# Causal mask inside the score product, biases as TensorE products, and normalising moved to ScalarE in a transformer layer

## The edit

The mask of the first pass goes into the product itself. The 13 spare rows of each head's 32 partitions hold powers of two: in `kpad` one fixed strip of 128 keys, repeated for every block, and in the token tile a fixed table for the queries. The turned queries are kept twice: `qtd` with the table, for the diagonal blocks, and `qta` (and `qtb`) with the table multiplied by zero. The key transfers now write 19 of 32 rows.

The biases of q, k, v and of the output projection are split into three bf16 rows, and a product of a matrix of ones by them opens each accumulation. `Wo` and `bo` are centred at the start, so that y has no mean to subtract, and x1 = y * rstd + x is one VectorE step into the tile of the residual. Normalising x, x1 and the output is a ScalarE activation with scale and bias; GpSimd makes the bias (-mean * rstd) in a further small step. ScalarE copies V and y from PSUM. The lists of steps of all engines are different ones.

```diff
+ROWS = 3
+MAX_ROWS = 3
+MASK_ROWS = HR - HD - MAX_ROWS
+MASK_KEYS = 3
...
+def mask_tables():
+    r, n = np.arange(GH * MASK_ROWS)[:, None], np.arange(P)[None, :]
+    q, k = np.clip(n - MASK_KEYS * r, -1, MASK_KEYS - 1), n - MASK_KEYS * r
+    left = np.where(q < MASK_KEYS - 1, np.float32(2.0) ** (-44.0 * q - 6.0), 0.0)
+    right = np.where((k >= 0) & (k < MASK_KEYS), -np.float32(2.0) ** (44.0 * np.clip(k, 0, MASK_KEYS - 1)), 0.0)
...
-        x1 = sb("x1", [P, NT, D])
+        x1 = x_res
...
                     for h in range(GH):
-                        sp.dma_start(kpad[HR * h:HR * h + HR, g, h, :],
-                                     ktall[HR * g:HR * g + HR, :]).then_inc(kpad_in[g], 16)
+                        sp.dma_start(kpad[HR * h:HR * h + HR - MASK_ROWS, g, h, :],
+                                     ktall[HR * g:HR * g + HR - MASK_ROWS, :]).then_inc(kpad_in[g], 16)
...
# TensorE
+                nc.tensor.matmul(psA[:, 1 + t % 2, 0:NQKV], ones_rows[:], bias_rows[:, QKV], start=True, stop=False)
                 for k in range(KT):
                     mm = nc.tensor.matmul(psA[:, 1 + t % 2, 0:NQKV], xnT[:, t % 2, k * P:(k + 1) * P],
-                                          wqkv[:, k, :], start=(k == 0), stop=(k == KT - 1))
+                                          wqkv[:, k, :], start=False, stop=(k == KT - 1))
...
-                mm = nc.tensor.matmul(psA[:, bank, :], qta[:, g % 2, qi * P:(qi + 1) * P],
-                                      kpad[:, g, :, j * P:(j + 1) * P], start=True, stop=(j < qi))
-                if j == qi:
-                    mm = nc.tensor.matmul(psA[:, bank, :].rearrange("p (h k) -> p h k", h=GH), identb[:],
-                                          maskb[:].rearrange("p (a k) -> p a k", a=1).to_broadcast([P, GH, P]),
-                                          start=False, stop=True)
+                turned = qtd if j == qi else qta
+                mm = nc.tensor.matmul(psA[:, bank, :], turned[:, g % 2, qi * P:(qi + 1) * P],
+                                      kpad[:, g, :, j * P:(j + 1) * P], start=True, stop=True)
...
+                nc.tensor.matmul(psX[:, 0:D], ones_rows[:], bias_rows[:, BO], start=True, stop=False)
                 for k in range(KT):
                     mm = nc.tensor.matmul(psX[:, 0:D], onT[:, k, t * P:(t + 1) * P],
-                                          wo[:, k, :], start=(k == 0), stop=(k == KT - 1))
+                                          wo[:, k, :], start=False, stop=(k == KT - 1))
...
# ScalarE
             def queries(b, g, src):
...
-                nc.scalar.activation(qta[:, g % 2, :], src.bitcast(BF16), copy).then_inc(qta_ready, 1)
+                nc.scalar.activation(qtd[:, g % 2, :], src.bitcast(BF16), copy).then_inc(qtd_ready, 1)
+                nc.scalar.activation(qta[:, g % 2, :], src.bitcast(BF16), ACT.Identity,
+                                     scale=not_mask).then_inc(qta_ready, 1)
...
+            def norm_x(b, t):
+                act.wait_ge(ln1_shift, b * NT + (t + 1))
+                if t == 0:
+                    act.wait_ge(xnT_mm, FROM + b * NT)
+                nc.scalar.activation(xn[:, t, :], x_pre[:, t, :], ACT.Identity, bias=sh1[:, t:t + 1],
+                                     scale=rt1[:, t:t + 1]).then_inc(xn_ready, 1)
+            def keep_v(b, t, before=None):
+                act.wait_ge(rope_done, b * NT + (t + 1))
...
+                nc.scalar.activation(vones[:, t, :, 0:HD], psA[:, 1 + t % 2, NQK:NQKV].rearrange("p (g d) -> p g d", g=NG),
+                                     copy).then_inc(v_ready, 1)
+            def keep_y(b, t):
+                act.wait_ge(wo_mm, FROM + b * NT + (t + 1))
+                act.wait_ge(x1_ready, FROM + b * NT + max(0, t - 1))
+                nc.scalar.activation(y[:, t % 2, :], psX[:, 0:D], copy).then_inc(y_ready, 1)
+            def scaled(b, t):
+                act.wait_ge(x1_shift, b * NT + (t + 1))
...
+                nc.scalar.activation(xs[:, t % 2, :], x1[:, t, :], ACT.Identity, bias=sh3[:, t:t + 1],
+                                     scale=rt3[:, t:t + 1]).then_inc(xs_ready, 1)
+            def finish(b, t):
+                act.wait_ge(f_shift, b * NT + (t + 1))
...
+                nc.scalar.activation(z2[:, t % 2, :], down_bank(t)[:, 0:D], ACT.Identity, bias=sh4[:, t:t + 1],
+                                     scale=rt4[:, t:t + 1]).then_inc(z2_ready, 1)
...
+            def set_keys(g):
+                nc.scalar.activation(kpad[:, g, :, :].rearrange("p h (n k) -> p (h n) k", k=P),
+                                     mask[:, 0:P].rearrange("p (a k) -> p a k", a=1).to_broadcast(
+                                         [P, GH * NT, P]), copy).then_inc(kpad_zero, 1)
...
# VectorE
-                nc.vector.tensor_tensor(qk[:, t % 2, :], psA[:, 1 + t % 2, 0:NQK], bqkv[:, 0:NQK],
-                                        ALU.add).then_inc(qk_ready, 1)
...
-                                        qk[:, t % 2, :].rearrange("p (a h d) -> p a h d", a=1, d=HD).to_broadcast(
+                                        psA[:, 1 + t % 2, 0:NQK].rearrange("p (a h d) -> p a h d", a=1, d=HD).to_broadcast(
...
             def add_x(b, t):
...
-                nc.vector.tensor_tensor(x1[:, t, :], z[:, t % 2, :], x_res[:, t, :], ALU.add).then_inc(x1_ready, 1)
+                nc.vector.scalar_tensor_tensor(out=x1[:, t, :], in0=y[:, t % 2, :], scalar=rt2[:, t:t + 1],
+                                               in1=x_res[:, t, :], op0=ALU.mult, op1=ALU.add).then_inc(x1_ready, 1)
...
-            def times_wo(b, t):       # y = psX + bo
-            def residual(b, t):       # z = (y - mean) * rstd
-            def norm_x(b, t):         # xn
-            def scaled(b, t):         # xs
-            def finish(b, t):         # z2
...
# GpSimd
+            def shift(n, t, sh, rt, mv, rstd_done, shift_done):
+                pool.wait_ge(rstd_done, n)
+                past_waits(pool)
+                nc.gpsimd.tensor_scalar(sh[:, t:t + 1], rt[:, t:t + 1], mv[:, t, 0:1], -1.0, ALU.mult,
+                                        ALU.mult).then_inc(shift_done, 1)
```

More of the change, by code:

```diff
@@ new lines @@
+    "ssmsmssmsvvsmmstssmmmssvsmsmssmssssmvmsmssmmssmvvsmssmmQmmvssmsmmvssmmssmstsmmssmsvvvsssmmmsssqmsssv"
+    "vmssmmsssvmmmtssmmssvsmbmmsssvsssmmmsssbmmsssmvvmsssmmvmmsssmmvsmmssmmsvsmmssmtsmssvsssEvsqEsssPsEss"
+    "PEssssvvvsssPsEPvEPsssEPEsssPssPssssvvvKttsssbvswsMsMwsMswssswsssMMsvvsssTvsssMMTvsssMMssTssMsMTvvvM"
+    "GtMObGOwMGMwOwGwTMOGOMTGMMTOMTMMGOGOGOddMMGOMdGMMOGMOMMdMMdMMdMMddN"), FIRST_STEPS)
+TENSOR_WHOLE = ordered((
+    "mmsssmmmsQsmsmssmsmsvmmmssvmsssmmsssmsmvvmssmmsmstssmmssmvmsssmmsmsvsmsmssmmsmsvmmssmvmsssmvvsssqmss"
+    "mmvsssmmvssmmmsssmvssmmsstmmsssvssmmmsssvvssmmmssvsmQmssmmvmmssmsmtssmmssmsmsvsmsmmssvvsssmmmssqvsss"
+    "mmmsssvvmsmmstsmssmvsssmmmbsssvssmmsssmmbssmmvvsmmmsssvsmmsmssmvmmssmstmssmmsmsvmmsssvEsssvsssEPssqs"
+    "EPEvvvsssPEsssPEssPEsssPssEPssPsssvvsvvsKtssstvbMMwssMwMssswssMswsssvvsMsMTssvMssTsvsssMMTsvsssMTvMM"
+    "vGtOGbOwMMwMGwOwGMMTOGOTGMTOTMMGOGOGOMMGMOddMGOMGOMMdMMdMMdMMdMMddN"), STEPS)
@@ L150 @@
+TENSOR_LAST = ordered((
+    "msmsmssmsmsmsmsQssmsmssmsmssvmmmsssmvmmsssmmsvvsmmmsstsmssmmvmmmsssmvmmmsssmvmmssmmssmsvvsssvsmssqss"
+    "mmmvvssmmmssmtsssmsmmsvsssmmsQssmmssssmmvsmmvmmssmvsmmssmtssmmsvsssmmmsvmssmmsmsvvsmssmmssvssqmmmsss"
+    "vssmsssmmmvvmssstmmmssvsssmmmssvsssmmsssbmvssmmmssvssmmbsssmmmvsmmssvmsssmmtssmmsmsvvsssvsssqsssvsss"
+    "sssvvsssvsssssstsssvvvssstssbsswsswsswssswssvssvssTsvTssvTsssvsTssvssGvvOtGObGwOwwwGTOGOTTGTOGOGOGOd"
+    "dGOGOGOdddddd"), STEPS)
 SCALAR_START = ordered((
-    "EEEEPPEEPEEPPPKWWWWWWq"), START_STEPS, SCALAR_STEPS)
+    "EPEPPEVeEVeVEEVEVEVPPVVKWWWWWWq"), START_STEPS, SCALAR_STEPS)
@@ L172 @@
 VECTOR_WHOLE = ordered((
[L173 to L176, removed]
+    "mmmmmmmmmmmmmmmmmmmmmmmmAAmmmtmmmAmmmmmmnimmmmmmmmmAmmmmmmtnmmmmAmmAmmmmmmmmmmmmtnmmmimmmmmmmmmtmmnB"
+    "mmmmmmmmmmmmmmmmmmmmmmmmmtinAABPPRRPRPRPRPPRRPRtntnMMyZMayxZyZaXMaxyXZMxMMXlaMxXlMlMMltnMMggMyMZyMZa"
@@ L182 @@
+    "DdD"), STEPS)
 GPSIMD_START = ordered((
@@ L231, in build @@
         nidenth = sb("nidenth", [P, P], F16)
-        maskb = sb("maskb", [P, P], BF16)
+        mask = sb("mask", [P, P + GH * MASK_ROWS + 1])
+        not_mask = mask[:, P + GH * MASK_ROWS:]
         ones = sb("ones", [P, P])
@@ L237, in build @@
         wo = sb("wo", [P, KT, D])
-        bqkv = sb("bqkv", [P, NQKV])
-        bo_b = sb("bo_b", [P, D])
+        bias = sb("bias", [ROWS, NQKV + D])
+        less = sb("less", [ROWS, 2])
+        bias_rows = sb("bias_rows", [P, NQKV + D], BF16)
+        ones_rows = sb("ones_rows", [P, P], BF16)
+        wmean = sb("wmean", [P, KT + 1])
+        junk = sb("junk", [P, D])
         w1T = sb("w1T", [P, KT, HT * P], F16)
@@ L280, in build @@
         rt1, rt2, rt3, rt4 = (sb(f"rt{i}", [P, NT]) for i in range(4))
+        sh1, sh3, sh4 = (sb(f"sh{i}", [P, NT]) for i in (0, 2, 3))
```

(143 more changed lines are left out.)

121 lines of the change are left out of this document (42 added, 79 removed), and 9 rows, old and new, of the table KINDS.

## What the kernel has to compute

```python
def attn(x):                                   # x: [4, 1024, 256]
    q = (x @ Wq + bq).reshape(B, T, 16, 16)    # k, v the same way with 4 heads
    xq, xk = rope(q), rope(k)                  # rounded to bf16
    qk = einsum('bhtd,bhsd->bhts', xq, repeat(xk, 4))
    qk = where(tril, qk, -inf)
    p = softmax(qk) * 256 ** -0.5
    return (p @ repeat(v, 4)) @ Wo + bo

def ffn(x):                                    # Q(w): ternary, clip(round(w / mean|w|), -1, 1)
    return (sigmoid(x @ Q(w1).T) * (x @ Q(w2).T)) @ Q(w3).T      # hidden width 704

x = x + layernorm(attn(layernorm(x)))
x = x + layernorm(ffn(layernorm(x)))
```

## Where the time went without the edit

| | kernel before |
|---|---|
| median of 3 runs | 789.19 us |
| profiled execution, its own time | 788.74 us |
| its span | 786.3 us |
| PE busy | 718.3 us (91%) |
| PE weight loads busy | 338.7 us (43%) |
| DVE busy | 638.2 us (81%) |
| ACT busy | 475.6 us (60%) |
| POOL busy | 250.5 us (32%) |
| mean granted TensorE clock | 0.99 |

### One profiled run, no edit

How to read it: one execution, slowest core, us unless ns; L and a number is a source line. 1 busy time by engine, 2 the same in 40 slices (tenths; PEclk the granted TensorE clock), 3 DMA queues, 4 the chain that set the end, 5 groups by cost and what they waited for, 6 DMA issues and landing times.

```text
span 786.3 us, 14109 instructions
## 1 busy us (share of the span) xinstructions
PE 718.3 (91%) x4663; PEld 338.7 (43%) x4714; DVE 638.2 (81%) x1389; ACT 475.6 (60%) x1030; POOL 250.5 (32%) x443
## 2 busy tenths in 40 slices
PE   4678999999988999999989999999999999999975
PEld 2423334454445344454445333455445433434444
DVE  6797988777988999886887999886988898855654
ACT  4607778666243677867342777876442678777440
POOL 3001213114367021122457220221456311213466
PEclk9899999999999999999999999999999999999989
DMA  7140000001001300001001300001000200000001
GB/s 221 29 132 1 1 1 2 1 11 31 15 1 60 103 2 1 1 0 43 15 1 40 122 1 1 1 2 41 15 1 28 81 1 2 1 1 1 1 8 48
DMA packets 19688, 20.97 MB, mean 27 GB/s; under 512 B 2720, under 2 KB 17312, under 8 KB 19616
## 3 DMA queue, kind: packets, MB, share of 16 engines
q1 hardware_dynamic: 19616, 20.06, 8.4%
HBM read 11.67 MB, written 4.19 MB: 20 GB/s over the span
## 4 chain that ended last, share of the span: by engine, by line
PE 74%; DVE 10%; ACT 6%; issue 5%; POOL 3%; another core or an unknown queue 1%; POOLq 0%; DVEq 0%; ACTq 0%
PE psF L571 16%; PE psF L548 14%; PE psA L527 14%; PE psF L626 8%; PE psA L463 5%; DVE pmax L885 4%; PE psX L597 4%; ACT probs L737 3%; PE psA L530 3%; PE psX L647 2%; PE psX L581 2%; PE psA L647 2%; POOL rt L1052 1%; PE psA L452 1%; PE psX L469 1%
## 5 line engine op out<-in xcount | busy, mean ns | idle before, releaser
L737 ACT ACTIVATE probs<-psF 128x512 f32<-128x512 f32 (+3 forms) x768 | 325.3, 496 | 120.4 <-PE psF L548 96.3
L885 DVE TENSOR_REDUCE pmax<-psA 128x4 f32<-128x512 f32 x576 | 364.0, 683 | 41.5 <-PE psA L527 29.8
L527 PE MATMUL psA<-kpad,qta 128*128 128x512 bf16 x576 | 194.1, 383 | 9.2 <-DVE pmax L885 4.9
L1083 POOL TENSOR_SCALAR_AFFINE_SELECT probs<-probs 128x512 f32<-128x512 f32 x128 | 82.2, 644 | 372.8 <-ACT probs L737 372.1
L548 PE MATMUL psF<-qtb,kpad 128*128 128x512 bf16 (+3 forms) x717 | 180.7, 324 | 7.4 <-ACT probs L737 3.7
L548 PEld LDWEIGHTS psF<-qtb,kpad 128*128 128x128 bf16 x768 | 69.6, 97 | 127.1 <-ACT probs L737 81.6
L571 PE MATMUL psF<-probs,vones 128*32 128x512 f32 (+3 forms) x1152 | 114.6, 495 | 1.1 <-ACT oT L747 0.2
L527 PEld LDWEIGHTS psA<-kpad,qta 128*128 128x128 bf16 x576 | 53.9, 97 | 95.4 <-DVE pmax L885 63.3
L1100 POOL TENSOR_TENSOR probs<-gt,probs 128x512 f16<-128x512 f32 x48 | 55.4, 1166 | 42.8 <-ACT probs L774 42.6
L1052 POOL TENSOR_TENSOR rt<-ve,neghalf 128x1 f32<-128x1 f32 (+1 forms) x104 | 61.1, 588 | 8.7
L1050 POOL TENSOR_SCALAR ve<-mv 128x1 f32<-128x1 f32 (+1 forms) x104 | 20.5, 197 | 105.9 <-DVE mv L933 68.2
(11 more groups left out here) (103 smaller groups left out, 750.4 us busy)
## 6 DMA issues: line engine op xcount, KB each, us to landing
x_pre<-in_L_attn_x SPq DMA_DIRECT2D x8, 512.0 KB, 4.8
kpad<-ktall SPq DMA_DIRECT2D x64, 64.0 KB, 2.0
x_res<-in_L_attn_x SPq DMA_DIRECT2D x4, 1024.0 KB, 7.0
out<-outb SPq DMA_DIRECT2D x32, 128.0 KB, 1.7
probs<-in_L_ffn_w SPq DMA_DIRECT2D x2, 640.0 KB, 6.7
probs<-in_L_ffn_w SPq DMA_DIRECT2D x1, 704.0 KB, 8.6
wqkv<-in_L_attn_Wq SPq DMA_DIRECT2D x1, 256.0 KB, 5.1
wo<-in_L_attn_Wo SPq DMA_DIRECT2D x1, 256.0 KB, 7.5
```

The source lines that it names most:

```text
L527: mm = nc.tensor.matmul(psA[:, bank, :], qta[:, g % 2, qi * P:(qi + 1) * P], kpad[:, g, :, j * P:(j + 1) * P], start=True, stop=(j < qi))
L737: nc.scalar.activation(probs[:, Q % RING, h, 0:n], psF[:, U % S_BANKS, 0:n], ACT.Exp).then_inc(exp_done, 1)
L885: nc.vector.tensor_reduce(pmax[:, qi, :, j], psA[:, max_bank(g, u, banks)[0], :].rearrange("p (h k) -> p h k", h=GH), AX.X, ALU.max).then_ ...
L1083: nc.gpsimd.affine_select(out=v, in_=v, compare_op=ALU.is_ge, fill=0.0, base=0, pattern=[[0, GH], [1, P]], channel_multiplier=-1).then_inc ...
```

## On the chip

Change in run time: +0.62%.

The changed kernel takes 794.50 us, the kernel before 789.95 us (medians of nine runs each): a ratio of 1.0062, 95% interval 1.0046 to 1.0078. It is slower by 0.6%, outside the forecast range of 762 to 786 us and on the other side of no change.

What follows compares the result with a forecast made beforehand. The prediction took TensorE to bound the attention and feed-forward stretches shown. It summed 789.2 - 12.6 (TensorE, net) - 6 (short waits) + 3 (ScalarE) = 773.6 us and predicted 774 us, range 762 to 786.

Steps and rivals of the forecast that it cites:

- A change counts there by what it takes from TensorE's queue: First batch's attention and feed-forward: TensorE bounds (busy 59.06 of 60 us, 37.08 of 40); work lifted off VectorE mostly becomes idle.
- The named danger: Attention: ScalarE's query copies and new passes hold up the exponentials, 32 us more, 803 us; chance of slower 0.11.
- The 128 mask products: Removed from TensorE, 512 columns each; 2.7% of the 786.3 us chain of waits, 21.2 us gained.
- The bias products: Added on TensorE: 32 of 384 columns and 32 of 256, at 0.42 ns a column, 8.6 us lost.
- masks and biases: TensorE: mask products removed (21.2 us) and bias products added (8.6 us), net 12.6 us less.
- Relief of VectorE, load on ScalarE, the new orders and the slower start: Feed-forward and tail: 6 us gained from short waits; ScalarE passes and query copies, at seams and start: 3 us lost.
- ScalarE's new passes: Five passes a block added on ScalarE, 32 x 5 of some 0.4 us, 64 us altogether.
- the predicted gain of 15.6 us: Whole kernel: from 789.2 us, less 12.6 on TensorE, less 6 for waits, plus 3 on ScalarE, to 773.6 us.

## Looking back

### Why the prediction was wrong

**The cause.** The prediction summed what the change takes from and adds to the engines and came to 774 us; the kernel took 794.50 us. What it had no term for is the transfer of the keys into their padded copies, which the change cuts from 32 rows to 19, so that it does not overwrite the mask. With 19 rows the first head group's keys are used 9.0 us after the first of their four transfers was issued, with 32 rows 4.8 to 5.2 us after it; TensorE stood still four times, 18.8 us in all. In the chain of waits the last of the four takes 6.7 to 6.9 us from issue to landing with 19 rows and 2.0 to 2.1 with 20. With the constant of the mask altered by one, so that each transfer writes 20 rows, and nothing else changed, the kernel took 774.79 us: 19.7 us less, and the waits on the keys were 2.3 us. And the kernel before with only its transfers cut to 19 rows took 810.47 us, 20.4 us more than it does with 32. So the rest of the change gains 15.2 us (790.02 - 774.79), the 19-row transfers lose 19.7, and the kernel ends 4.6 us slower (794.50 - 789.95).

Why 19 rows are slow: during the 9 us the mean busy share of the 16 DMA engines was 0.06, which is one engine in use; with 32 rows it was 0.26 to 0.32, with 20 rows 0.15 to 0.18. Each 19-row transfer brought one packet under 512 B, each 20-row transfer ten and each 32-row transfer sixteen, and at most 2, 10 and 16 packets were under way at once. The Trainium skill, page "DMA: Bandwidth & Descriptors", section "Why a DMA increments its semaphore by 16 and not by 1", says that a transfer issued by SyncE is spread over the largest number of engines, up to 16, that divides the slowest dimension of both its sides. By that rule 32 rows use 16 engines, 20 rows 10 and 19, a prime, one. The traces agree: the small packets of a transfer number 16, 10 and 1, and the share of 0.06 is that of one engine.

**The step that failed.** "A change counts there by what it takes from TensorE's queue" left out when its operands arrive. The diff showed the transfer shrink from 32 rows to 19, and the prediction gave it no term at all: it put it at nothing without a reason. What it cost is 19.7 us. The trace of the kernel before shows how little room there was (start us, us, engine, line, what; in brackets TensorE's idle time before it):

```profile
32.06 6.49 SPq L399 DMA_DIRECT2D kpad<-ktall  x9
36.86 0.38 PE L527 MATMUL psA<-kpad,qta 128*128 128x512 bf16 x1 [2.10 <-issue]
```

At the start the keys were issued at 32.06 us and used at 36.86, with TensorE idle for the last 2.1 us of it, and at the next seams they were used 5.0 to 5.2 us after the issue, so a landing at 9 us had to show. The transfer sits between the turned keys of a batch and the first product of its row maxima, and TensorE, whose order of steps is fixed, stood still until that product could start.

**Of the 19.7 us, 16.5 are waits** (18.8 less 2.3). The other 3.2 were not measured by themselves. Behind the waits at the later seams TensorE ran at 1.2 GHz for a while: after waits of 4.8 and 4.9 us the granted clock was 0.50 from 371 to 375 us and from 555 to 559, and after a wait of 2.0 us it was 0.61 from 187 to 191. With 20-row transfers it was 1.00 at all three seams. The Trainium skill, page "TensorE: Matmul & The Clock Gate", section "HAM oscillation — how this bites in real kernels", describes this pattern, waits on a DMA that let the clock fall so that the products behind them start at half rate. These traces agree, with the waits of 4.8 and 4.9 us.

**The named danger did not come.** The prediction's slower case was ScalarE becoming the pace of the attention at 803 us. In the stretch of attention from 100 to 160 us ScalarE was busy for 50.74 us and TensorE for 59.97, so there the copies and new passes were absorbed. The result was slower for another reason than the one that was feared.

**Term by term, with the 20-row transfers:**

- The 128 mask products were put at 21.2 us, by their share of the chain of waits. Put back, they cost 16.1 us (790.93 against 774.79). The share was read as a gain, but put back, the products hold 24.4 us of the chain and only 16.1 are gained without them: by the two chains, work of GpSimd and ScalarE takes part of their place. Some 0.8 us go with the clock, which without them was 0.62 in the first batch's row maxima and with them 0.96. The rest is not settled.
- The bias products were put at 8.6 us, by 0.42 ns a column. Without them the kernel took 768.41 us, so they cost 6.4 (5.7 when each time is set against the kernel before on its own chip). Net, masks and biases gave 9.7 us instead of 12.6.
- Relief of VectorE, load on ScalarE, the new orders and the slower start were put at 3 us gained. The remainder is 790.02 - 774.79 - 9.7 = 5.5 us gained. These parts were not separated. VectorE's busy time fell by 66 us, where the prediction had about 90.
- ScalarE's new passes were taken as some 0.4 us each. Plain copies are (388 ns, out of PSUM), but those with a scale and a bias from a column took 562 ns for the same 256 elements out of PSUM and 601 out of SBUF. The Trainium skill, page "ScalarE: Activation LUTs", section "What ACT_TABLE_LOAD costs", gives about 93 ns for each such operand. The trace agrees where source and size are the same: 562 - 388 is 174 ns for two, and a query copy with a scale from a column took 1139 ns against 1047 without, 92 for one.

That the predicted gain of 15.6 us came to within 0.4 us of that of the kernel with 20-row transfers (790.02 - 774.79 = 15.2) is in part luck: two terms were too large by 5.1 and 2.2 us in opposite directions, and the remainder was 2.5 us too small.

### What to carry to other kernels

When a change alters the shape of a transfer, look at the number of rows as well as the bytes: here a group of 19-row transfers could be used after 9.0 us, a group of 32-row ones after 4.8 or less, and a mean DMA share of 1/16 all through a wait was the sign of it in the profile. Before a diff is costed by engine time, note for each buffer it touches how long after its issue it is used, and price the landing against that slack. A share of the chain of waits is not yet a gain: 128 products that held 24.4 us of it gave back 16.1. And an idle TensorE can cost twice: 16.5 of the 19.7 us here were waits, and the lower clock behind them is the likely part of the other 3.2.

### What was not expected of the hardware

Taking products away from TensorE lowered its clock. In the first batch's row maxima, where VectorE sets the pace at full clock, with a mask product on each diagonal block the granted clock was 0.96 between 37 and 66 us, and without them 0.62 with the same 20-row transfers, and TensorE's busy time was longer with fewer products (25.28 us for 100 against 20.59 us for 118). In the changed kernel with 19-row transfers the same stretch had a clock of 0.57. With the bias products taken out as well it was 0.65. These are stretches of one profile each, but the mean clock of whole executions agrees: 0.991 to 0.997 in all ten with the mask products, 0.979 to 0.986 in all four without. The time hardly changes with it, as VectorE needs as long for 17 row maxima (10.27 us) as TensorE at half clock for their products (10.17). Why the clock fell stays open.
